# Third layer's experts: rows turned four tiles ahead instead of three, and three of the four first additions moved to GpSimd

### Which function is being tuned?

```python
xn = _layernorm(x, axis=-1)
x = x + _L2_attn_ref(xn, ...) + _L2_ffn_ref(xn, ...)

# _L2_ffn_ref
top_vals, top_idx = jax.lax.top_k(logits, TOPK)          # TOPK = 2
rw = softmax(top_vals)
gu = xt @ Wgu + bgu                                       # per expert
gate, up = min(gate, 7), clip(up, -7, 7)
out_e = ((up + 1) * gate * sigmoid(1.702 * gate)) @ Wd + bd
out = sum over the two chosen experts of rw * out_e
```

### Which lines change?

On TensorE one more `turn` is put ahead of the loop, and iteration j turns tile j + 4 instead of j + 3. VectorE's program of the loop is the same. After its 47 returns, GpSimd adds `mixed[0]` to `x` for the chunks 1, 2 and 3, as each chunk's semaphore arrives, and VectorE, which still makes both additions of chunk 0, waits for GpSimd's count before it adds `mixed[1]` to the others.

```diff
@@ block.gpsimd
                 for j in range(T):
                     pool.wait_ge(down_taken, j + 1)
                     route.return_rows(done, j)
+                for c in range(1, NC):
+                    pool.wait_ge(route.loaded[c], 32)
+                    rows = slice(c * TPC, (c + 1) * TPC)
+                    nc.gpsimd.tensor_tensor(core.x[:, rows, :], core.x[:, rows, :], mixed[0][:, rows, :], ALU.add).then_inc(first_added, 1)
@@ block.tensor
                 climb(1)
+                turn(3)
                 for j in range(T):
-                    if j + 3 < T:
-                        turn(j + 3)
+                    if j + 4 < T:
+                        turn(j + 4)
                     if j + 2 < T:
                         climb(j + 2)
                     descend(j)
@@ block.vector
                 for c in range(NC):
                     dve.wait_ge(route.loaded[c], 32)
                     rows = slice(c * TPC, (c + 1) * TPC)
-                    for results in mixed:
-                        order.then(nc.vector.tensor_tensor(core.x[:, rows, :], core.x[:, rows, :], results[:, rows, :], ALU.add))
+                    if c == 0:
+                        order.then(nc.vector.tensor_tensor(core.x[:, rows, :], core.x[:, rows, :], mixed[0][:, rows, :], ALU.add))
+                    else:
+                        dve.wait_ge(first_added, c)
+                    order.then(nc.vector.tensor_tensor(core.x[:, rows, :], core.x[:, rows, :], mixed[1][:, rows, :], ALU.add))
```

More of the change, by code:

```diff
@@ L2424, in l2_experts @@
         downed, down_taken = core.sem("l2e_downed"), core.sem("l2e_down_taken")
+        first_added = core.sem("l2e_first_added")
         with nc.Block() as block:
```

### What did one profiled run look like?

One profiled execution on the slowest core, in us unless ns is written; L12 is line 12 of the kernel. 1 busy time (PEld: TensorE's weight loads), 2 busy tenths in 40 slices (PEclk: granted clock), 3 DMA queues, 4 the chain that ended last, 5 costly groups with the idle time before them and its releaser, 6 DMA issues. The chain is left out here.

```text
span 890.6 us, 19727 instructions
## 1 busy us (share of the span) xinstructions
PE 664.5 (75%) x7260; PEld 517.7 (58%) x7268; DVE 627.2 (70%) x1725; ACT 341.2 (38%) x797; POOL 363.3 (41%) x511
## 2 busy tenths in 40 slices
PE   1676899999987476899999979134698772686996
PEld 1265777777765354677777768132476551353685
DVE  3688477777766573977777764568555668798986
ACT  1554222222222164666666643221124441565421
POOL 1560244454450546455555407553733663020111
PEclk9878699999999595999999999756888996798999
DMA  2000000000000400040000206264447543100001
GB/s 57 1 1 0 14 4 2 3 3 3 3 3 1 82 1 6 2 125 10 9 6 9 77 2 187 84 115 79 122 135 210 156 135 120 37 0 1 1 19 29
DMA packets 61684, 41.32 MB, mean 46 GB/s; under 512 B 11888, under 2 KB 58048, under 8 KB 61600
## 3 DMA queue, kind: packets, MB, share of 16 engines
q1 hardware_dynamic: 57824, 32.43, 14.9%
q0 software_dynamic: 3776, 7.78, 2.4%
HBM read 26.72 MB, written 13.47 MB: 45 GB/s over the span
## 5 line engine op out<-in xcount | busy, mean ns | idle before, releaser
L1752 ACT ACTIVATE l1a_weights<-l1a_score,l1a_low_top 128x128 f32<-128x128 f32 (+1 forms) x256 | 90.4, 425 | 32.4 <-DVE l1a_low_top L1784 30.6
L1784 DVE TENSOR_REDUCE l1a_low_top<-l1a_score 128x2 f32<-128x512 f32 (+1 forms) x96 | 66.1, 688 | 47.5 <-PE l1a_score L1661 32.9
L1612 POOL TENSOR_TENSOR l1a_q_of<-l1a_q_rows,l_quad_of 128x1024 fp32r<-128x1024 f32 x32 | 59.9, 1895 | 36.4 <-ACT l1a_q_rows L1741 36.4
L1807 DVE COPY l1a_weightsT<-l1a_flip 128x512 f32<-128x512 f32 x96 | 65.3, 680 | 0.6 <-PE l1a_flip L1696 0.5
L1292 POOL DMA_INDIRECT l_done<-l2e_done,l2r_rows x47 | 46.2, 983 | 40.8 <-DVE l2e_done L2505 40.2
L1658 PE MATMUL l1a_score<-l1a_k_rows,l1a_q_of 128*128 128x128 f32 (+1 forms) x256 | 52.4, 308 | 13.0 <-ACT l1a_weights L1752 10.6
L1696 PE MATMUL l1a_flip<-eye,l1a_weights 128*128 128x128 f32 x384 | 58.4, 275 | 0.6
L1658 PEld LDWEIGHTS l1a_score<-l1a_k_rows,l1a_q_of 128*128 128x128 f32 x256 | 37.5, 197 | 27.8 <-ACT l1a_weights L1752 20.6
L1696 PEld LDWEIGHTS l1a_flip<-eye,l1a_weights 128*128 128x128 f32 x384 | 46.6, 143 | 3.0 <-issue 0.6
L1275 POOL DMA_INDIRECT l_rows<-l2r_sent,l2r_slot x32 | 31.4, 980 | 25.2 <-DVE l2r_slot L1259 12.5
L2912 POOL TENSOR_TENSOR l3t_h<-l3t_level,l3t_scale 128x704 f32<-128x704 f32 x8 | 11.1, 1387 | 73.1 <-DVE l3t_level L3023 58.6
(11 more groups left out here) (557 smaller groups left out, 1959.3 us busy)
## 6 DMA issues: line engine op xcount, KB each, us to landing
l2e_wgu<-in_l_wgu SPq DMA_DIRECT2D x47, 128.0 KB, 2.1
l1e_w<-in_l_w SPq DMA_DIRECT2D x46, 128.0 KB, 2.4
l_rows<-l2r_rows SPq DMA_DIRECT2D x1, 3055.0 KB
l2e_wd<-in_l_wd SPq DMA_DIRECT2D x47, 64.0 KB, 1.9
l2r_rows<-l_rows SPq DMA_DIRECT2D x3, 780.0 KB, 6.1
l2e_mixed<-l_done SPq DMA_DIRECT2D x8, 256.0 KB, 4.5
l_rows<-l1r_rows SPq DMA_DIRECT2D x1, 1483.5 KB, 11.5
l1r_rows<-l_rows SPq DMA_DIRECT2D x3, 387.0 KB, 4.3
```

The costliest lines, as they stand in the source:

```text
L1612: nc.gpsimd.tensor_tensor(q_of[i][:, 4 * g:4 * g + 4, :], rep(q_rows[:, g, :], 1, 4), rep(lat.quad_of[:, 0, 0:4], 2, L), ALU.mult).then_in ...
L1752: last = nc.scalar.activation(weights[s % 2][:, n * width:(n + 1) * width], score[s % 2][:, n * width:(n + 1) * width], ACT.Exp, bias=low_ ...
L1784: nc.vector.tensor_reduce(low_top[:, s % 2, 0:len(heads)], score[s % 2][:, :].rearrange("p (h k) -> p h k", k=key_tiles * P), AX.X, ALU.ma ...
L1807: nc.vector.tensor_copy(weightsT[s % 4][:, :], flip[s % 2][:, :]).then_inc(moved, 1)
```

### What were the times without the change?

| what | us |
|---|---|
| three runs | 890.69, 897.02, 900.59 |
| median | 897.02 |
| profiled execution, first to last instruction | 890.6 |
| TensorE busy in it | 664.5 (75%) |
| VectorE busy in it | 627.2 (70%) |
| third layer's experts, first turn to last bn_stats | 672.1 to 761.2 |

### What happened to the run time?

Faster: a run takes 0.67% less time than it did.

| | median of the runs, us | runs | ratio to before, 95% interval |
|---|---|---|---|
| before | 896.82 | 14 (890.69 to 900.93) | |
| changed | 890.05 | 14 (886.01 to 894.75) | 0.9933 (0.9912 to 0.9955) |
| changed, a second time (beside 896.01 before) | 889.07 | 12 (884.00 to 894.00) | 0.9926 (0.9900 to 0.9953) |

What follows compares the result with a forecast made beforehand. A ring of waits through TensorE's turn was taken to bound the experts' loop. With 7.2 us from the drain and 0.2 from the additions, the median of 897.0 less 7.4 gave 889.6 us, range 884.6 to 895.

Steps and rivals of the forecast that it cites:

- The ring: Experts' loop: `hidden`, `descend`, turn, copy and clamp wait on each other; breaking it takes VectorE from 1.44 to 0.93 us a tile.
- Rival 4: Experts' loop: another wait replaces the turn, pace stays near 1.44 us, only the additions change: 896.8 us; chance 0.05.
- The drain: GpSimd's returns up to the end of the last one: 7.2 us earlier, 2.7 to 8.8, ending at 739.3.
- The allowance of 0.7 for `hidden`: Returns in the loop: 0.7 us lost in all to waiting while `hidden` reads two SBUF operands, at most 2.1.
- rival 2: After the loop: returns wait until rounding ends at 741.0, two or three left; gain 2.3 + 0.2, 894.5 us; chance 0.17.
- rival 3: Returns slip 5.5 us in the loop, five or more wait for rounding and end 0.8 later; 898.1 us; chance 0.05.
- rival 1: Result loads land evenly and no return meets a two-operand instruction: 8.8 + 1.4 us less, 886.8 us; chance 0.13.
- The cover: Between loop and additions: rounding ends at 741.0, before the first landing at 744.9; VectorE idle some 4 us.
- The additions: After the result loads' issue: three additions moved to GpSimd, 0.2 us earlier, from 0.3 later to 1.4 earlier.
- landed at 10.1 but held till 10.6: GpSimd's addition of the fourth chunk: landed 10.1 us after the first issue, waits for VectorE's addition until 10.6.
- shifts as a whole: From the fourth layer on, everything moves together, with TensorE idle about as long ahead of it as before.
- The rule that spoke against the row: Returns beside rounding: skill calls tensor_tensor harmless, 2-port tensor_scalar a delay (0.74 us each); the stretched return at 744.42 disagreed.

Runs made afterwards that it cites:

- The rounding inside the loop: Against the turns alone: the rounding of the fourth layer's weights cut into eight pieces, one in each of iterations 36 to 43; 898.45 us, one run.
- the turns alone: Against the changed kernel: GpSimd's three additions taken out, VectorE makes all eight, turns still four tiles ahead; 888.25 us, ratio 0.9924 to before.
- the additions alone: Against the changed kernel: turns back to three tiles ahead, three additions still on GpSimd; 900.33 us, ratio 1.0040 to before.

### Why was the prediction right, and where it was not?

*The ring is broken, and the returns take over.* Shown: copies 0.96 us apart without idle time, weights binding from about tile 32 (33 was said), returns 1.26 apart with idle times of 0.30 between them, and with the rounding in the loop the end moves with the last return one to one. Rival 4 is out.

*The drain: 7.2 us said, 8.93 measured.* Term by term: the 46 steps took 739.02 - 680.90 = 58.12 us, so they gained 7.58 where 58.0 had been set. The allowance of 0.7 for `hidden` came to nothing: the 0.12 are steps of 1.263 us instead of 1.26, and no return ahead of the last took more than 0.97. The prediction's reading of `hidden` itself was right. In all traces, the thirteen returns that began 0.04 to 0.14 us into it took 0.98 to 1.07, and ended 0.82 to 0.84 after its end; one of them stands in the timeline of before:

```profile
739.19 0.29 DVE L2518 SCALAR_TENSOR_TENSOR l2e_hidden<-l2e_bent,l2e_lift 128x128 f32<-128x128 f32 x1
739.30 1.02 POOL L1292 DMA_INDIRECT l_done<-l2e_done,l2r_rows  x1 [0.48 <-DVE l2e_done L2505]
```

In the changed kernel none fell there. A return that began at most 0.03 into `hidden` took 0.95 to 0.97, and it was `hidden` that took up to 0.35 instead of 0.29 (the row at 701.12 is such a one); one that began later than 0.14 lost nothing, since `hidden` ends soon enough. The rounding took 0.59 from the last return, 0.9 was set, and 0 to 1.3 were seen in other executions. And the first return came 0.82 us earlier, since the ring was broken for the first tiles too: this was left out.

*Rivals 2 and 3 did not happen.* VectorE left the loop 60.1 us after its first copy, not 58.9, because the weight loads took 49.56 us from the first of their 27 tiles to the last instead of 48.2. They took 48.99 to 51.18 in the eight executions with the turns moved and all returns, 48.20 and 48.47 in the two with the turns as before, and 47.89 with half of the returns left out. So they seem to slow beside denser returns; the cause is not shown. With the later rounding, its large operations held two returns, one or none, where rival 2 had two or three left and rival 3 five. Nor does the lock last until the rounding ends: in the second profile of the changed kernel a held return ended 0.89 us after its tensor_tensor, and the next 0.83 after a tensor_scalar, with the rounding still at work. The prediction had counted the tensor_scalar as gaps; they hold a return as well. The rounding inside the loop, which held six returns, shows what that costs: 4.7 us. Of rival 1 the drain came true in size (8.8 said), and the additions did not.

*The cover: 4 us said, 0.98 measured.* The rounding ended at 745.29 (743.97 + 1.32 for its last operation), and the first addition started at 746.28. The forecast loop end was 1.2 us too early, and the first landing came 1.6 us earlier in the stage than said (70.66 after the first copy against 72.28). It still held in this execution.

*The additions: 0.2 us earlier said, 1.76 later measured, and this is the step that failed.* Three of its assumptions broke. GpSimd's addition costs 1.25 us, not 1.15, and that with VectorE idle beside it (the row at 749.70); of the pair at 751.38 (2.72) the first, which began within VectorE's addition of 751.06, took 1.5. The hold-up between the engines was given the wrong turn: "landed at 10.1 but held till 10.6" let VectorE go first. In fact the fourth chunk had landed by the time GpSimd was done with the third, its addition began at once, and VectorE's was the one that waited (1.66 instead of 0.69). That the two exclude each other is the rule of the Trainium skill that the prediction named (page "SBUF — State Buffer", section "Who interferes with whom"), and the row at 752.98 agrees. And the second chunk landed 7.85 us after the first issue, not 6.6. This last is not the change's doing: it came at 7.96 with VectorE alone. With one queue it lay between 6.65 and 9.05 in the six executions in which an engine waited for it, and at 6.54 or less in that of before; what sets it is not settled, but two queues took it off the path in both of their executions. At like landings the additions cost 0.5 to 0.9 us (15.19 against 14.73 with the turns alone; 14.30 against 13.43). So of the 1.76 about 1.3 are the landing and 0.5 the additions themselves. Besides, the prediction's own chain of steps ends at 13.35 against 13.43, a gain of 0.1 where it entered 0.2.

*The next block "shifts as a whole": it did not.* It began 2.36 us after VectorE's end instead of 1.43. One rule fits all runs of this block: 5.3 us after GpSimd's last operation or 1.43 after VectorE's, whichever is later. The prediction had no term for GpSimd's end. In the trace of before GpSimd is done 14.7 us ahead of VectorE, so its end costs nothing there; but the DRAIN that makes 3.9 of the 5.3 us stands in that trace too (the row of L2426), among the sequencers' instructions. With this, the additions cost 0.93 us more.

So the forecast of 889.6 came out because a drain forecast 1.7 us too small met additions forecast 1.96 too cheap and a hand-over of 0.93 that was not there: -7.4 said, -6.24 in the stage, -6.8 in the medians. That most of the gain would come from the drain was foreseen; that the sum came within half a microsecond is luck. The additions' half should have been forecast as a loss of some 2 us: 1.83 lie between the changed kernel and the turns alone in the profiles, 2.48 between the additions alone and before, and the latter's ratio of 1.0040 lies clear of 1.

*The rule that spoke against the row.* By the Trainium skill (same section) a tensor_tensor does not hold up descriptor generation and a tensor_scalar in a 2-port mode does. The second agrees with the runs, up to 0.57 us for a tensor_scalar of 128 x 1120, though no trace tells the mode. The first does not: eleven returns that began within a tensor_tensor of 128 x 1120, in eight executions, ended 0.82 to 0.91 us after its end, and the five that began 0.25 to 0.59 ahead of one took 0.95 to 0.96.

### What carries over to other kernels?

Breaking a ring of waits is worth what the next resource leaves: list the paces of all streams through the loop (0.96, 1.26 and 1.63 us a tile here) and find which backlog ends last, then look what meets it on the way out. Before work is given to an idle engine, ask who waits for that engine after its last instruction, and read the sequencers' rows at the block's end too: here GpSimd's late additions cost as much at the block's end as in their hand-overs. Large VectorE operations with their operands in SBUF did not go well here beside a stream of GpSimd scatters that set the end.

### What did the hardware show that was not expected?

- This block ends 5.29 to 5.31 us after GpSimd's last operation, be it an addition of 1.25 us or a memset of 0.10, in five executions of four kernels; VectorE's last operation costs 1.43 to 1.44. Of the 5.3 us 3.9 are GpSimd's DRAIN, after 47 indirect DMAs in the block; after 23 it was 2.0 and 2.2, and less than 0.1 in a block without any.
- VectorE's operations of 128 x 1120, tensor_tensor and tensor_scalar alike, hold up a GpSimd return that starts within them until 0.82 to 0.91 us after their end, and so does `hidden` (128 x 128, two SBUF operands, 0.29 us). A return takes 0.96 us anyway, so `hidden` costs it 0.11 at most, and only where it begins 0.04 to 0.14 into it. The reduction over 128 x 1120 and the reciprocal of 128 x 70 hold up none.
- Where a held return and the next large operation follow each other, they fall into step: the return starts 0.03 to 0.04 us after the operation, and the loss is the whole 1.16 instead of half of it.
- With SyncE's issues split over two queues, eight loads of 256 KB were issued within 1.97 us instead of 3.65 to 4.75, and the second chunk had landed 6.2 and 6.3 us after the first issue, without a wait; with one queue an engine waited for it until 6.65 to 9.05 us in six executions.
